# Expert blocks of one or two parts of 128 slots in place of blocks of 256, in a two-layer language model tower

## The chip, the cores and the metric

The kernel runs on one core of a Trainium2 chip. The metric is the device time of one execution in microseconds (us). The core has a matrix engine (TensorE, in the profile PE, with its weight loads shown apart as PEld), a vector engine (DVE), a scalar engine (ACT), GpSimd (POOL), a queue engine that issues transfers (SP), and 16 DMA engines.

## The reference, cut to what matters

4096 tokens (2 sequences of 2048) pass through an embedding, attention, a mixture of experts (MoE), a second attention and a quantized MLP. The change lies in the mixture of experts: 8 experts, each token goes to its best two, all in float32, width 256, inner width 816.

```python
scores = softmax(xf @ gate_w.T + gate_b)            # [4096, 8]
top_w, top_idx = top_k(scores, 2);  top_w /= top_w.sum(-1)
for e in range(8):                                  # w_e is 0 where the token didn't choose e
    h = silu((xf @ gp_w[e].T + gp_b[e]) * (xf @ up_w[e].T + up_b[e]))   # [*, 816]
    y += w_e[:, None] * (h @ down_w[e].T + down_b[e])
```

The kernel gathers the rows that chose an expert, so 8192 rows (two for each token) have to pass an expert's weights.

## The kernel before, in words

Stages follow each other with a barrier between: embedding, attention "A", `moe_layer`, attention "B", the MLP "F". In `moe_layer` three stages bear names: `gate` (tiles `Mg_`), `route` (`Mr_`), `experts` (`Me_`).

`route` gives each of the 8192 (token, expert) pairs a slot. An expert's slots begin at a multiple of `BLOCK` = 256, so that a block holds rows of one expert alone. The number of blocks is fixed when the kernel is built, at the largest that any routing could need: `BLOCKS` = (8192 + 8*255)//256 = 39. DVE does nearly all of it as one chain: `Chain.step` makes each operation wait for the one before. First come the best two experts, then how many tokens each expert has (`upto`), how many blocks (`blocks`), where they begin (`base`), the slot of each pair (`pos`, `slots`), and the expert of each block (`block_rows`). Then a loop over the pairs turns slots into the table `slot_token` (which token lies in a slot): DVE makes two one-hot tiles for each 128 pairs, PE multiplies them into `ps_slot` (L1507, L1509, L1529).

`experts` runs over the 39 blocks, three buffers in a ring (`R` = 3, `b.slot` = block modulo 3). For a block b:

- POOL waits until the down projection of the block three before is done (`down_done`), copies the indices, and starts three indirect DMAs: two of 128 rows of the block's tokens (L1595), one of the expert's whole weights, 128 x 5102 floats = 2.61 MB (L1597).
- PE `turn_rows`: transposes the rows to [256 features, slots] (L1611); ACT copies them to `rows_t`.
- PE `step`: for each of seven parts m of the inner width (`FT` = 7, the last of 48) the up and gate products, `ps_h[bank]` [128, 2, 256 slots] (L1641). The weights are the stationary operand, the block's slots the moving one: 26 matmuls, which the profile records as 52, each with a weight load of its own. Three banks of PSUM go round: part m waits until `prod` of part m-3 is made (`prod_out`).
- ACT: `gated` = gate product + bias (L1673), and `hid` = silu(prod) of the part before (L1664). DVE: `prod` = (up + bias) * gated (L1702).
- At m = 2 (`DOWN_AT`) PE puts in the down projection of the block before (L1622: here the hidden values of 128 slots are stationary, 256 columns of weights move, 7 parts for each of the two groups `SUBS` of 128 slots, 28 records), and the transposes of the block after. So the down projection of block b starts when b's seven parts and parts 0 and 1 of b+1 are through PE, and waits for the last `hid` of b.
- DVE copies the result out of PSUM (L1692), SP stores it (L1717).

`every_block` writes the first block and the last two out, and runs a loop of three blocks for those between. Attention "B" gathers each token's two results from `slot_out` by `slots`.

Of the kernel before, what the change touches and what calls it, by code (L numbers as in the profile page):

```python
# [40 lines left out]
BLOCK = 256  # L41

BLOCKS = (2 * TOKENS + EXPERTS * (BLOCK - 1)) // BLOCK
# [1342 lines left out]
def route(nc, logits, weight, slots, slot_token, block_rows, tag):  # L1386
# [6 lines left out]
    with ExitStack() as ctx:  # L1393
        sb, pm, sem = alloc(nc, ctx, tag)
        E3 = [128, TILES, EXPERTS]
        NS = BLOCKS * SUBS
        prob, z, tie, eq, pick1, pick2, chosen = (sb(n, E3, F32) for n in (
            "prob", "z", "tie", "eq", "pick1", "pick2", "chosen"))
        totals, upto, pos, hit = (sb(n, E3, F32) for n in ("totals", "upto", "pos", "hit"))
# [8 lines left out]
        fill = sb("fill", [128, EXPERTS, TOKENS // BLOCK], F32)  # L1408
        full = sb("full", [128, EXPERTS, TOKENS // BLOCK], F32)
        blocks, ends, base = (sb(n, [128, EXPERTS], F32) for n in ("blocks", "ends", "base"))  # L1410
        block_no = sb("block_no", [128, BLOCKS, EXPERTS], F32)
        past = sb("past", [128, BLOCKS, EXPERTS], F32)
        expert = sb("expert", [128, BLOCKS], F32)
# [15 lines left out]
        def _(pool):  # L1429
# [3 lines left out]
            nc.gpsimd.iota(fill[:], pattern=[[0, EXPERTS], [BLOCK, TOKENS // BLOCK]], base=0, channel_multiplier=0, **io).then_inc(consts, 1)  # L1433
            nc.gpsimd.iota(block_no[:], pattern=[[1, BLOCKS], [0, EXPERTS]], base=0, channel_multiplier=0, **io).then_inc(consts, 1)
# [5 lines left out]
        def _(dve):  # L1440
            dve.wait_ge(consts, 6)
# [36 lines left out]
            count = upto[:, TILES - 1, :].unsqueeze(2).to_broadcast([128, EXPERTS, TOKENS // BLOCK])  # L1478
# [13 lines left out]

            do(v.tensor_tensor(past[:], block_no[:], ends[:].unsqueeze(1).to_broadcast([128, BLOCKS, EXPERTS]), ALU.is_ge))
            do(v.tensor_reduce(expert[:], past[:], AX.X, ALU.add))
            do(v.tensor_scalar(expert[:], expert[:], float(EXPERTS - 1), 128.0, ALU.min, ALU.mult))
# [44 lines left out]
def experts(nc, rows_in, table, slot_token, block_rows, slot_out, ident, tag):  # L1540

    with ExitStack() as ctx:
# [28 lines left out]
        assert BLOCKS % R == 0  # L1571
# [5 lines left out]
        def every_block(eng, step):  # L1577

            step(Turn(R, 0, 0), False)
            with eng.Fori(0, BLOCKS // R - 1) as i:  # L1580
                for c in range(1, R + 1):
                    step(Turn(R, i, c), False)
            for c in range(BLOCKS - R + 1, BLOCKS):
                step(Turn(R, 0, c), c == BLOCKS - 1)

        @block.gpsimd
        def _(pool):
            def step(b, last):
# [3 lines left out]
                nc.gpsimd.tensor_copy(which[s][:, 1:1 + SUBS], slot_token[:, bass.ds(b.n * SUBS, SUBS)])  # L1592
                pool.drain()
                for j in range(SUBS):
# [8 lines left out]
        def _(pe):  # L1603
            nc.tensor.nop().then_inc(down_done, R)

            def turn_rows(b):
                pe.wait_ge(x_in[b.slot], b.fills * 16 * SUBS)
                pe.wait_ge(copied, b.n + 1)
                for j in range(SUBS):
# [5 lines left out]
            def down(b):  # L1615
# [3 lines left out]
                for j in range(SUBS):  # L1619
# [7 lines left out]
            def step(b, last):  # L1627
                s = b.slot
# [21 lines left out]
        def _(act):  # L1650
# [4 lines left out]
            def copy_rows(b):  # L1655
                act.wait_ge(turned, b.n + 1)
                nc.scalar.copy(rows_t[b.slot][:], ps_t[:]).then_inc(copied, 1)

            def silu(b, m):
                at, size = PARTS[m]  # L1660
# [3 lines left out]
                nc.scalar.activation(hid[b.slot][at:at + size, m, :], prod[bank(b, m)][at:at + size, :], ACT.Silu).then_inc(hid_out, 1)  # L1664

            def step(b, last):
# [376 lines left out]
```

## Time and profile before

| | |
|---|---|
| median of 3 runs | 4395.75 us (4395.52 to 4397.98) |
| profiled execution: its time / its span | 4400.33 / 4398.5 us |
| mean granted TensorE clock, share of full speed | 0.956 |
| PE busy | 4074.7 us (93%) |
| DVE busy / ACT busy | 3252.7 (74%) / 2706.8 us (62%) |
| stage `route`, from its first POOL operation to the next stage | 1662.7 to 1726.0 us |
| stage `experts`, from its first matmul with weights to the last copy | 1740.2 to 2463.9 us |

How to read it: the stages come one after another, so the change can only act within `route` and `experts`, some 790 of 4400 us, and through what stands at their ends. Times in rows are us from the start of the span. The profiled execution took 4.6 us more than the median of the runs. A matmul's record runs on past the start of the next, so the time of a stream of equal matmuls is read from starts, not from durations.

### The profile page before, as it was taken

The numbers are of one execution on the slowest core, as the hardware profiler recorded it, in microseconds if no ns is written. First come the engines' busy times: TensorE is split into PE (matmuls) and PEld (weight loads), VectorE is DVE, ScalarE is ACT, GpSimd is POOL, SyncE is SP. The second block draws the span as 40 slices with busy tenths as digits, with TensorE's granted clock in tenths as the row PEclk, the third lists the DMA queues.
The fourth block names the chain that finished last, engine by engine and source line by source line (L and its number), as shares of the span: only waits on it lengthen the run. The fifth ranks groups of instructions, "written<-read, shape, count | busy, mean of one in ns | idle before, by whom it ended". The sixth has DMA issues, their size and how long they took to land. (4 is left out here: it accounts for less than half of the span.)

```text
span 4398.5 us, 87686 instructions
## 1 busy us (share of the span) xinstructions
PE 4074.7 (93%) x34580; PEld 1924.0 (44%) x34580; DVE 3252.7 (74%) x4011; ACT 2706.8 (62%) x5191; POOL 435.8 (10%) x785
## 2 busy tenths in 40 slices
PE   7789999999999976999999567999999999998898
PEld 5323333333333355888888432333333333334565
DVE  6789999999999745222222377999999999993998
ACT  4368888888888831333333224888888888885121
POOL 4000000000000001111111330000000000000000
PEclk9789999999999985999999788999999999999999
DMA  3311111111111021544444241111111111101000
GB/s 108 105 43 39 34 42 39 34 42 39 33 43 39 15 87 58 192 169 168 169 169 166 81 134 51 44 36 41 44 35 42 43 36 42 43 22 54 9 14 16
DMA packets 171770, 288.03 MB, mean 65 GB/s; under 512 B 74451, under 2 KB 127526, under 8 KB 166438
## 3 DMA queue, kind: packets, MB, share of 16 engines
q1 hardware_dynamic: 156950, 156.47, 12.1%
q0 software_dynamic: 14480, 126.79, 8.2%
q8 instruction: 242, 3.96, 0.4%
q14 instruction: 98, 0.80, 0.1%
HBM read 229.13 MB, written 53.22 MB: 64 GB/s over the span
## 5 line engine op out<-in xcount | busy, mean ns | idle before, releaser
L1109 DVE TENSOR_REDUCE A_tile_max<-A_ps_max 128x1 f32<-128x1024 f32 x1024 | 1205.3, 1219 | 125.2 <-PE A_ps_max L920 96.5
L1109 DVE TENSOR_REDUCE B_tile_max<-B_ps_max 128x1 f32<-128x1024 f32 x1024 | 1205.2, 1219 | 124.3 <-PE B_ps_max L920 98.1
L1087 ACT ACTIVATE B_probs<-B_ps_s 128x512 f32<-128x512 f32 x2048 | 1110.1, 596 | 200.1 <-PE B_ps_s L938 178.4
L1087 ACT ACTIVATE A_probs<-A_ps_s 128x512 f32<-128x512 f32 x2048 | 1110.1, 596 | 199.6 <-PE A_ps_s L938 177.9
L938 PE MATMUL B_ps_s<-B_q_rows,B_k_rows 105*32 105x512 bf16 x8192 | 628.6, 382 | 17.9 <-ACT B_probs L1087 10.3
L938 PE MATMUL A_ps_s<-A_q_rows,A_k_rows 99*32 99x512 bf16 x8192 | 628.4, 382 | 17.1 <-ACT A_probs L1087 10.3
L1702 DVE SCALAR_TENSOR_TENSOR Me_prod<-Me_ps_h,Me_wts,Me_gated 128x256 f32<-128x256 f32 (+1 forms) x273 | 132.4, 485 | 573.9 <-ACT Me_gated L1673 556.0
L952 PE MATMUL B_ps_o<-B_probs,B_v_ones 128*32 128x512 f32 x4096 | 533.2, 595 | 10.1 <-ACT B_out_t L1093 7.2
L952 PE MATMUL A_ps_o<-A_probs,A_v_ones 128*32 128x512 f32 x4096 | 533.0, 595 | 10.1 <-ACT A_out_t L1093 7.3
L1641 PE MATMUL Me_ps_h<-Me_rows_t,Me_wts 128*128 128x256 f32 (+1 forms) x2028 | 446.7, 381 | 7.8 <-DMA Me_wts<-in_experts,Me_which 7.8
L918 PE MATMUL B_ps_max<-B_k_rows,B_q_rows 54*128 54x512 bf16 x1024 | 397.1, 433 | 39.3 <-DVE B_tile_max L1109 36.8
L918 PE MATMUL A_ps_max<-A_k_rows,A_q_rows 48*128 48x512 bf16 x1024 | 400.3, 437 | 31.0 <-DVE A_tile_max L1109 25.6
L1641 PEld LDWEIGHTS Me_ps_h<-Me_rows_t,Me_wts 128*128 128x128 f32 (+1 forms) x2028 | 382.5, 190 | 60.7 <-DMA Me_wts<-in_experts,Me_which 8.2
L920 PE MATMUL A_ps_max<-A_low_half 48*128 48x512 bf16 x1024 | 401.2, 437 | 0.0
L920 PE MATMUL B_ps_max<-B_low_half 54*128 54x512 bf16 x1024 | 397.3, 433 | 0.0
L938 PEld LDWEIGHTS B_ps_s<-B_q_rows,B_k_rows 105*32 105x32 bf16 x8192 | 176.9, 95 | 471.4 <-ACT B_probs L1087 284.8
L938 PEld LDWEIGHTS A_ps_s<-A_q_rows,A_k_rows 99*32 99x32 bf16 x8192 | 177.0, 95 | 470.3 <-ACT A_probs L1087 285.3
L918 PEld LDWEIGHTS B_ps_max<-B_k_rows,B_q_rows 54*128 54x128 bf16 x1024 | 139.2, 141 | 354.7 <-issue 198.3
L918 PEld LDWEIGHTS A_ps_max<-A_k_rows,A_q_rows 48*128 48x128 bf16 x1024 | 139.7, 141 | 350.6 <-issue 199.2
L1673 ACT ACTIVATE Me_gated<-Me_ps_h,Me_wts 128x256 f32<-128x256 f32 (+1 forms) x273 | 128.9, 472 | 234.6 <-PE Me_ps_h L1641 231.1
L1622 PE MATMUL Me_ps_y<-Me_wts,Me_hid 128*128 128x256 f32 (+1 forms) x1092 | 265.0, 390 | 1.5 <-ACT Me_hid L1664 1.5
L1622 PEld LDWEIGHTS Me_ps_y<-Me_wts,Me_hid 128*128 128x128 f32 (+1 forms) x1092 | 197.9, 189 | 62.4 <-issue 38.8
(321 smaller groups left out, 3410.5 us busy)
## 6 DMA issues: line engine op xcount, KB each, us to landing
M_slot_out<-Me_outs SPq DMA_DIRECT2D x39, 256.0 KB
A_q_rows<-A_parts_q SPq DMA_DIRECT2D x128, 64.0 KB
A_k_rows<-A_parts_k SPq DMA_DIRECT2D x64, 128.0 KB
A_spread<-A_all_inv SPq DMA_DIRECT2D x128, 64.0 KB, 2.0
B_q_rows<-B_parts_q SPq DMA_DIRECT2D x128, 64.0 KB
B_k_rows<-B_parts_k SPq DMA_DIRECT2D x64, 128.0 KB
B_spread<-B_all_inv SPq DMA_DIRECT2D x128, 64.0 KB, 2.0
A_parts_q<-A_low_half SPq DMA_DIRECT2D x24, 256.0 KB, 2.6
```

The costliest lines, as they stand in the source:

```text
L918: nc.tensor.matmul(pair[0], q[0:KX_ALL, t:SEQ:KT], k[0:KX_ALL, 2 * m * 512:(2 * m + 1) * 512], start=True, stop=True)
L920: nc.tensor.matmul(pair[1], low[64:64 + KX_ALL, t:SEQ:KT], low[64:64 + KX_ALL, SEQ + m * 512:SEQ + (m + 1) * 512], start=True, stop=True). ...
L938: m = nc.tensor.matmul(ps_s[x % 3][c:c + 32, :], k_rows[h.slot][0:KM, kt * 128 + c:kt * 128 + c + 32], q_rows[h.slot][0:KM, qb * 512:(qb + ...
L952: m = nc.tensor.matmul(ps_o[32 * qb:32 * qb + 32, :], v_ones[h.slot][:, kt, :], probs[:, n, :], start=kt == 0, stop=kt == KT - 1)
L1087: nc.scalar.activation(probs[:, n % PROBS, :], ps_s[bank_turn(h, n) % 3][:], ACT.Exp, scale=scale).then_inc(exp_done, 1)
L1109: nc.vector.tensor_reduce(tile_max[:, h.slot % 2, n // QB, n % QB // MW:n % QB // MW + 1], ps_max[p % 2][:].rearrange("p a n -> p (a n)"), ...
L1622: mm = nc.tensor.matmul(ps_y[b.slot][:, j, :], hid[b.slot][k, m, j * 128:(j + 1) * 128], wts[b.slot][k, DOWN + m * DIM:DOWN + (m + 1) * DI ...
L1641: mm = nc.tensor.matmul(ps_h[bank(b, m)][0:width, x, :], wts[s][:, c:c + width], rows_t[s][:, k, :], start=k == 0, stop=k == HALVES - 1)
L1673: nc.scalar.activation(gated[bank(b, m)][at:at + size, :], ps_h[bank(b, m)][0:size, int(m < FT - 1), :], ACT.Identity, bias=wts[b.slot][0: ...
L1702: nc.vector.scalar_tensor_tensor(prod[bank(b, m)][rows_of, :], ps_h[bank(b, m)][rows_of, 0, :], wts[b.slot][rows_of, UPB + m:UPB + m + 1], ...
```

## The change

Slots are counted in parts of 128. An expert's parts are taken two at a time into blocks of two parts (28 such blocks in all, `PAIRED`), and an odd last part, or what doesn't fit, goes into a block of one part (15, `SINGLE`). At most 71 parts can be needed (`PARTS_MAX`), so 43 blocks are run. In the ring of three, `slot` 0 and 1 hold large blocks and slot 2 a small one; the last block, alone at its place, is small. `experts` works on `subs(b) * 128` slots: a small block has one gather of rows, half as many transposes, the same number of up and gate matmuls with half the moving columns, and half of the down projection. The weights are loaded for each block as before. `route` has to find for each expert the pairs, the odd part, and two bases, and for each block its expert out of two lists.

```diff
-BLOCK = 256
-BLOCKS = (2 * TOKENS + EXPERTS * (BLOCK - 1)) // BLOCK
+PART = 128
+BLOCK = 2 * PART
+PARTS_MAX = (2 * TOKENS + EXPERTS * (PART - 1)) // PART
+PAIRED = (2 * TOKENS // PART - EXPERTS) // 2
+SINGLE = PARTS_MAX - 2 * PAIRED
+BLOCKS = PAIRED + SINGLE
...
-            do(v.tensor_reduce(blocks[:], full[:], AX.X, ALU.add))
-            do(v.tensor_tensor_scan(ends[:], ones[:, 0:EXPERTS], blocks[:], 0.0, ALU.mult, ALU.add))
-            do(v.tensor_tensor(base[:], ends[:], blocks[:], ALU.subtract))
+            do(v.tensor_reduce(parts[:], full[:], AX.X, ALU.add))
+            do(v.tensor_reduce(pairs[:], full[:].rearrange("p e (k j) -> p e k j", j=2)[:, :, :, 1], AX.X, ALU.add))
+            do(v.scalar_tensor_tensor(single[:], pairs[:], -2.0, parts[:], ALU.mult, ALU.add))
+            do(v.tensor_tensor_scan(pair_ends[:], ones[:, 0:EXPERTS], pairs[:], 0.0, ALU.mult, ALU.add))
+            do(v.tensor_tensor_scan(single_ends[:], ones[:, 0:EXPERTS], single[:], 0.0, ALU.mult, ALU.add))
+            do(v.tensor_tensor(base[:], pair_ends[:], pairs[:], ALU.subtract))
...
-            do(v.tensor_tensor(pos[:], pos[:], base[:].unsqueeze(1).to_broadcast(E3), ALU.add))
+            do(v.tensor_tensor(odd[:], pos[:], each(paired), ALU.is_ge))
+            do(v.tensor_tensor(odd[:], odd[:], each(odd_base), ALU.mult))
+            do(v.tensor_tensor(pos[:], pos[:], each(base), ALU.add))
+            do(v.tensor_tensor(pos[:], pos[:], odd[:], ALU.add))
...
+        def subs(b):
+            return 1 if b.slot == 2 or lone(b) else 2
...
-                for j in range(SUBS):
+                for j in range(subs(b)):
                     nc.gpsimd.indirect_dma_start(rows[s][:, j, :], None, rows_in, bass.IndirectOffsetOnAxis(
...
-                            mm = nc.tensor.matmul(ps_h[bank(b, m)][0:width, x, :], wts[s][:, c:c + width],
-                                                  rows_t[s][:, k, :], start=k == 0, stop=k == HALVES - 1)
+                            mm = nc.tensor.matmul(ps_h[bank(b, m)][0:width, x, 0:n], wts[s][:, c:c + width],
+                                                  rows_t[s][:, k, 0:n], start=k == 0, stop=k == HALVES - 1)
...
-                nc.scalar.activation(hid[b.slot][at:at + size, m, :], prod[bank(b, m)][at:at + size, :], ACT.Silu).then_inc(hid_out, 1)
+                nc.scalar.activation(hid[b.slot][at:at + size, m, 0:n], prod[bank(b, m)][at:at + size, 0:n], ACT.Silu).then_inc(hid_out, 1)
```

Here n is `subs(b) * PART`; ACT's `gated`, DVE's `prod` and the copies are cut to n slots in the same way.

On PE, at the end of the program, where the last three blocks of before and the last three of after are written out, before has (`Me_ps_h` up and gate, `Me_ps_y` down, `Me_ps_t` transposes; the last number is the moving columns, a row of x16 is the parts 2 to 5):

```order
L1641 MATMUL Me_ps_h<-Me_rows_t,Me_wts 128x256 x8
L1622 MATMUL Me_ps_y<-Me_wts,Me_hid 128x256 x14
L1611 MATMUL Me_ps_t<-ident,Me_rows 128x128 x4
L1641 MATMUL Me_ps_h<-Me_rows_t,Me_wts 128x256 x16
L1641 MATMUL Me_ps_h<-Me_rows_t,Me_wts 112x256 x2
L1641 MATMUL Me_ps_h<-Me_rows_t,Me_wts 128x256 x8
L1622 MATMUL Me_ps_y<-Me_wts,Me_hid 128x256 x14
```

and after, from part 2 of the last large block on:

```order
L1696 MATMUL Me_ps_h<-Me_rows_t,Me_wts 128x256 x16
L1696 MATMUL Me_ps_h<-Me_rows_t,Me_wts 112x256 x2
L1696 MATMUL Me_ps_h<-Me_rows_t,Me_wts 128x128 x8
L1677 MATMUL Me_ps_y<-Me_wts,Me_hid 128x256 x14
L1666 MATMUL Me_ps_t<-ident,Me_rows 128x128 x2
L1696 MATMUL Me_ps_h<-Me_rows_t,Me_wts 128x128 x16
L1696 MATMUL Me_ps_h<-Me_rows_t,Me_wts 112x128 x2
L1696 MATMUL Me_ps_h<-Me_rows_t,Me_wts 128x128 x8
L1677 MATMUL Me_ps_y<-Me_wts,Me_hid 128x256 x7
```

The order of the work is the same. A small block has as many up and gate matmuls with 128 columns each, and 7 instead of 14 down; the down projection of a large block that a small one follows stands behind only two short parts.

On DVE, in `route`, behind the running counts `upto`, before has:

```order
L1479 TENSOR_TENSOR Mr_full<-Mr_upto,Mr_fill 128x128
L1480 TENSOR_REDUCE Mr_blocks<-Mr_full 128x8
L1481 SCALAR_TENSOR_TENSOR Mr_ends<-Mr_ones,Mr_blocks 128x8
L1482 TENSOR_TENSOR Mr_base<-Mr_ends,Mr_blocks 128x8
L1483 TENSOR_SCALAR Mr_base<-Mr_base 128x8
L1485 TENSOR_TENSOR Mr_pos<-Mr_upto,Mr_totals 128x256
```

and after the chain goes on at the same place with (7 of its 14 rows ahead of `pos`):

```order
L1497 TENSOR_TENSOR Mr_full<-Mr_upto,Mr_fill 128x256
L1498 TENSOR_REDUCE Mr_parts<-Mr_full 128x8
L1499 TENSOR_REDUCE Mr_pairs<-Mr_full 128x8
L1500 SCALAR_TENSOR_TENSOR Mr_single<-Mr_pairs,Mr_parts 128x8
L1501 SCALAR_TENSOR_TENSOR Mr_pair_ends<-Mr_ones,Mr_pairs 128x8
L1502 SCALAR_TENSOR_TENSOR Mr_single_ends<-Mr_ones,Mr_single 128x8
L1503 TENSOR_TENSOR Mr_base<-Mr_pair_ends,Mr_pairs 128x8
```

Between `upto` and the loop over pairs, the chain has 16 more operations than before: 8 of 8 columns, one more reduction of `full` (which is 256 wide instead of 128), 3 of 256 columns on `odd` and `pos`, and 4 on `past_odd` and `expert` (two 344 wide, two 43 wide). Its blocks count 43 in place of 39, so `past` is 344 wide, not 312. The one-hot tile `high_hot` is 71 columns wide, not 78.

## Rows read from the trace of the kernel before

**Rows 1.** The page: the span.

```profile
span 4398.5 us, 87686 instructions
```

**Rows 2.** Windows: start:end, length, busy (count) by engine, clock, DMA share, GB/s.

```profile
1625.00:1632.00 7.00, 7.00 (x35) 7.00 (x35) 2.94 (x8) 1.52 (x3) 0.00 (x0) 0.50 0.46 152
1662.70:1726.00 63.30, 38.88 (x132) 33.23 (x132) 50.77 (x185) 1.67 (x2) 1.81 (x6) 0.50 0.00 0
1740.20:2463.90 723.70, 721.45 (x3272) 595.30 (x3272) 155.78 (x312) 244.27 (x585) 120.11 (x188) 1.00 0.45 165
```

**Rows 3.** Timeline of PE, one block of `experts`: start, us, engine, line.

```profile
2004.57 11.39 PE L1641 MATMUL Me_ps_h<-Me_rows_t,Me_wts 128*128 128x256 f32 x52
2015.80 6.79 PE L1622 MATMUL Me_ps_y<-Me_wts,Me_hid 128*128 128x256 f32 x28
2022.52 0.66 PE L1611 MATMUL Me_ps_t<-ident,Me_rows 128*128 128x128 f32 x4
2023.02 11.39 PE L1641 MATMUL Me_ps_h<-Me_rows_t,Me_wts 128*128 128x256 f32 x52
```

**Rows 4.** Timeline of weight loads in `gate`.

```profile
1623.85 3.54 PEld L1360 LDWEIGHTS Mg_ps_g<-Mg_gw,Mg_rows_t 128*128 128x128 f32 x16
1627.13 1.76 PEld L1348 LDWEIGHTS Mg_ps_t<-ident,Mg_rows 128*128 128x128 f32 x8
```

**Rows 5.** Timeline of PE in the MLP.

```profile
4116.84 0.82 PE L1893 MATMUL Fm_ps_t<-ident,Fm_hid 128*128 128x128 f32 x6
```

**Rows 6.** Timeline of PE in the loop of `route`.

```profile
1696.31 4.59 PE L1529 MATMUL Mr_ps_slot<-Mr_high_hot,Mr_low_hot 128*128 128x78 f32 x16 [0.16 <-DVE Mr_high_hot L1509]
1701.06 4.59 PE L1529 MATMUL Mr_ps_slot<-Mr_high_hot,Mr_low_hot 128*128 128x78 f32 x16 [0.17 <-DVE Mr_high_hot L1509]
```

**Rows 7.** Timeline of ACT and DVE in the block of rows 3.

```profile
2010.06 0.47 ACT L1673 ACTIVATE Me_gated<-Me_ps_h,Me_wts 128x256 f32<-128x256 f32 x1 [0.95 <-PE Me_ps_h L1641]
2010.68 0.48 DVE L1702 SCALAR_TENSOR_TENSOR Me_prod<-Me_ps_h,Me_wts,Me_gated 128x256 f32<-128x256 f32 x1 [1.24 <-ACT Me_gated L1673]
...
2012.65 0.47 ACT L1673 ACTIVATE Me_gated<-Me_ps_h,Me_wts 48x256 f32<-48x256 f32 x1
...
2013.27 0.49 DVE L1702 SCALAR_TENSOR_TENSOR Me_prod<-Me_ps_h,Me_wts,Me_gated 48x256 f32<-48x256 f32 x1 [0.37 <-ACT Me_gated L1673]
2013.79 0.41 ACT L1664 ACTIVATE Me_hid<-Me_prod 48x256 f32<-48x256 f32 x1 [0.24 <-DVE Me_prod L1702]
```

**Rows 8.** Timeline, the last down projection.

```profile
2456.28 6.90 PE L1622 MATMUL Me_ps_y<-Me_wts,Me_hid 128*128 128x256 f32 x28 [1.53 <-ACT Me_hid L1664]
```

**Rows 9.** Timeline of POOL, and landing times of weights and of rows.

```profile
2004.34 0.19 POOL L1591 COPY Me_which<-M_block_rows 128x1 int32 x1 [13.64 <-PE Me_ps_y L1622]
...
2008.24 0.95 POOL L1597 DMA_INDIRECT Me_wts<-in_experts,Me_which  x1 [0.30 <-issue]
...
DMA to landing us min/median/max: 9.4/9.9/12.3
...
DMA to landing us min/median/max: 2.6/2.8/5.0
```

**Rows 10.** Timeline of DVE in `route`.

```profile
1678.43 0.29 DVE L1480 TENSOR_REDUCE Mr_blocks<-Mr_full 128x8 f32<-128x128 f32 x1
1678.75 0.17 DVE L1481 TENSOR_TENSOR_SCAN Mr_ends<-Mr_ones,Mr_blocks 128x8 f32<-128x8 f32 x1
1678.96 0.17 DVE L1482 TENSOR_TENSOR Mr_base<-Mr_ends,Mr_blocks 128x8 f32<-128x8 f32 x1
...
1679.36 0.42 DVE L1485 TENSOR_TENSOR Mr_pos<-Mr_upto,Mr_totals 128x256 f32<-128x256 f32 x1
1679.82 0.42 DVE L1486 TENSOR_TENSOR Mr_pos<-Mr_pos,Mr_ps_rank 128x256 f32<-128x256 f32 x1
...
1682.99 0.48 DVE L1493 TENSOR_TENSOR Mr_past<-Mr_block_no,Mr_ends 128x312 f32<-128x312 f32 x1
1683.51 0.48 DVE L1494 TENSOR_REDUCE Mr_expert<-Mr_past 128x39 f32<-128x312 f32 x1
```

More of the change, by code:

```diff
@@ L1407, in route @@
         before = sb("before", [128, 128], F32)
-        fill = sb("fill", [128, EXPERTS, TOKENS // BLOCK], F32)
-        full = sb("full", [128, EXPERTS, TOKENS // BLOCK], F32)
-        blocks, ends, base = (sb(n, [128, EXPERTS], F32) for n in ("blocks", "ends", "base"))
+        fill = sb("fill", [128, EXPERTS, FILLS], F32)
+        full = sb("full", [128, EXPERTS, FILLS], F32)
+        parts, pairs, single, pair_ends, single_ends, paired, base, odd_base = (sb(n, [128, EXPERTS], F32) for n in (
+            "parts", "pairs", "single", "pair_ends", "single_ends", "paired", "base", "odd_base"))
         block_no = sb("block_no", [128, BLOCKS, EXPERTS], F32)
         past = sb("past", [128, BLOCKS, EXPERTS], F32)
+        past_odd = sb("past_odd", [128, BLOCKS, EXPERTS], F32)
+        expert_odd = sb("expert_odd", [128, BLOCKS], F32)
         expert = sb("expert", [128, BLOCKS], F32)
@@ L1491, in _ @@
                 do(v.tensor_copy(slots[:, :, k], slot_f[k][:]))
[L1493 removed]
+            of_blocks = lambda x: x[:].unsqueeze(1).to_broadcast([128, BLOCKS, EXPERTS])
+            do(v.tensor_tensor(past[:], block_no[:], of_blocks(pair_ends), ALU.is_ge))
+            do(v.tensor_tensor(past_odd[:], block_no[:], of_blocks(single_ends), ALU.is_ge))
             do(v.tensor_reduce(expert[:], past[:], AX.X, ALU.add))
+            do(v.tensor_reduce(expert_odd[:], past_odd[:], AX.X, ALU.add))
+            do(v.tensor_tensor(expert[:], expert[:], expert_odd[:], ALU.add))
+            do(v.scalar_tensor_tensor(expert[:], past[:, :, EXPERTS - 1], -float(EXPERTS), expert[:], ALU.mult, ALU.add))
             do(v.tensor_scalar(expert[:], expert[:], float(EXPERTS - 1), 128.0, ALU.min, ALU.mult))
@@ L1570, in experts, with lone, part, rows_due @@
         DOWN_AT = 2
-        assert BLOCKS % R == 0
+        assert PAIRED == 2 * (SINGLE - 1)
+        def lone(b):
+            return isinstance(b.turn, int) and b.c == BLOCKS - 1
+        def subs(b):
+            return 1 if b.slot == 2 or lone(b) else 2
+        def part(b):
+            turn = b.turn + b.c // R
+            if lone(b):
+                return PARTS_MAX - 1
+            return turn + 2 * PAIRED if b.slot == 2 else turn * 4 + 2 * b.slot
+        def rows_due(b):
+            if lone(b):
+                return 16 * (2 * (SINGLE - 1) + 1)
+            return b.fills * 16 * subs(b)
         def bank(b, m):
@@ L1582, in every_block @@
                     step(Turn(R, i, c), False)
-            for c in range(BLOCKS - R + 1, BLOCKS):
+            for c in range(BLOCKS - R, BLOCKS):
                 step(Turn(R, 0, c), c == BLOCKS - 1)
@@ L1606, in turn_rows @@
             def turn_rows(b):
-                pe.wait_ge(x_in[b.slot], b.fills * 16 * SUBS)
+                pe.wait_ge(x_in[b.slot], rows_due(b))
                 pe.wait_ge(copied, b.n + 1)
-                for j in range(SUBS):
+                for j in range(subs(b)):
                     for f in range(HALVES):
@@ L1618, in down @@
                 pe.wait_ge(outs_out, b.n + 1)
-                for j in range(SUBS):
+                for j in range(subs(b)):
                     for m, (at, size) in enumerate(PARTS):
@@ L1656, in copy_rows @@
                 act.wait_ge(turned, b.n + 1)
-                nc.scalar.copy(rows_t[b.slot][:], ps_t[:]).then_inc(copied, 1)
+                n = subs(b) * PART
+                nc.scalar.copy(rows_t[b.slot][:, :, 0:n], ps_t[:, :, 0:n]).then_inc(copied, 1)
             def silu(b, m):
-                at, size = PARTS[m]
+                (at, size), n = PARTS[m], subs(b) * PART
                 act.wait_ge(prod_out, b.n * FT + m + 1 + R)
```

50 lines of the change are left out of this document (33 added, 17 removed).

## The prediction

> **What bounds the kernel now.** First the page: the span is 4398.5 us [rows 1], and the stages lie one behind another. Then the windows of the two stages that the change touches. In `route` (63.3 us) DVE is busy for 50.8 us, the clock of PE is granted at 0.50 (1.2 GHz), and PE is not what is waited for: DVE's operations form one chain. In `experts` (723.7 us) PE is busy for 721.5 us at a granted clock of 1.00 (2.4 GHz), while DVE has 155.8 and ACT 244.3 us of work and the DMA engines 0.45 of their time [rows 2]. So in `experts` PE alone sets the end.
>
> Then the timeline of PE for one block. The reader is to see starts: the up and gate records begin at 2004.57, the down projection at 2015.80, the transposes at 2022.52, and the next block's at 2023.02 [rows 3]. A block takes 18.45 us: 11.23 for 52 records (0.216 each), 6.72 for 28 down, 0.50 for 4 transposes. There is no gap in it, so 39 blocks give 719.6 us, and the window of 723.7 us holds only the start and the tail besides.
>
> **The change part by part.**
>
> *The large blocks* keep every instruction. 28 of them take 28 * 18.45 = 516.6 us.
>
> *A small block* has 52 up and gate records with 128 moving columns. This shape isn't in the trace, and it is the number that decides, since each record still has its load of 128x128 weights. Four readings bound it:
> - The moving part. Records of 256 columns start 0.216 us apart, 512 cycles of 2.4 GHz and 2 to 3 ns more, so 128 columns need 0.107 + 0.0025 = 0.109 us, if the load isn't longer.
> - The load. In `gate` 16 loads for matmuls with only 8 moving columns take from 1623.85 to 1627.13, 0.205 us each [rows 4], at clock 0.50 [rows 2]. At full clock that is 0.103 us, just under 0.107, so it fits beneath a short matmul.
> - Both together, for transposes. Six transposes of 128x128 floats, each with a load, take 0.82 us [rows 5]. A record of 256 columns lasts 11.39 - 51 * 0.216 = 0.37 us, 128 columns less are 0.107 less, so the last of the six takes 0.27 and the five ahead of it (0.82 - 0.27) / 5 = 0.110 us each.
> - Both together, for real matmuls, from above. In `route` 16 records of 78 columns repeat every 4.75 us [rows 6], 0.297 us each at half clock, and DVE is what they wait for. That is 0.148 us at full clock, for a pace that DVE sets.
>
> I take 0.110, by the transposes, the nearest in shape: 52 * 0.110 = 5.72 us. The down projection of a small block has half the records in the same shape: 3.36 us. Two transposes take 0.25 us. The sum is 9.33 us, against 9.22 for half a block. 15 small blocks take 140.0 us, all 43 take 656.6 us, and the difference to 719.6 is **-63.0 us**.
>
> The first reading is worth weighing against a rule. In the stream of rows 3 a load (0.103 us by rows 4) and a matmul of 0.213 us share 0.216 us, so the load lies wholly beneath the matmul of the same full array. The Trainium skill, "TensorE: Matmul & The Clock Gate", section "What overlaps and what doesn't", says that a weight load overlaps with matmuls in flight only when the row groups differ. By it the two would add up, and this trace's 0.216 us disagrees. Its section "Back-to-back issue gap" says that the pace of load and matmul pairs is set by both, and that short ones under-count if the load is left out; what that would do here is the rival of serial loads below.
>
> *ACT and DVE beneath a small block.* Its parts follow each other every 8 * 0.110 = 0.88 us on PE. Part m waits for `prod` of part m-3. In a large block `gated` starts 0.3 us after PE is through a part (the last part ends at 2015.80 - 16 * 0.216 = 2012.34, `gated` starts at 2012.65), `prod` starts 0.62 us later and takes 0.48 [rows 3, 7]. These 1.4 us, not yet shortened for half the columns, lie beneath the two parts between, 1.76 us, so that by this loop PE never waits, with 0.36 us to spare. I take nothing for it.
>
> *A new short wait.* The down projection of a large block now stands behind two short parts, 1.76 us, where it stood behind 3.46. The last `hid` of a block ends at 2013.79 + 0.41 = 2014.20, 1.86 us after PE was through the last part [rows 7]. In the tail, where nothing else delays it, the down projection starts after 1.53 us of idle time [rows 8], counted from the end of a record that lasts 0.16 longer than its share: 1.7 us. So PE waits 0 to 0.15 us at each of the 14 passages from large to small. I take 0.1: **+1.4 us**. What is queued behind it on PE are the next block's transposes and parts, which move by as much.
>
> *The weights.* There are 43 loads instead of 39. POOL's copy starts when the down projection is done, and its weight DMA 3.9 us later (2004.34 to 2008.24); the weights land 9.9 us after that at the median, 12.3 at worst [rows 9]. So a buffer is filled 13.8 us (at worst 16.2) after it came free. The tightest case is the second large block's buffer. It comes free within the small block, and until its next use there lie the small block's transposes (0.5) and last 36 records (4.0), 11.2 of the next large block, the small block's down projection (3.4) and 0.5 of transposes: 19.6 us. It is hidden with 3.4 to 5.8 us to spare. The shortest distance between two releases is 4.5 + 16 * 0.216 + 3.4 = 11.3 us, longer than one transfer of 9.9, so no queue builds up. The rows (2.8 us to land) are needed within those 11.3 us and are issued ahead of the weights. One gather less for each small block saves nothing, since POOL waits anyway. Cost 0; cover gone, it is the rival below.
>
> *The tail.* The last block is small: its copy (0.3 us less, half of DVE's columns), its store and the shorter last steps give about **-0.6 us**.
>
> *`route`.* Of the chain's new operations 8 are 8 columns wide, at 0.21 us from start to start (1678.75 to 1678.96), 1.7 us. Three of 256 columns take 0.46 each (1679.36 to 1679.82), 1.4 us. The extra reduction is 0.32, and `full` and `parts` at double width add 0.13 each, 0.6 together. `past_odd` and `expert_odd` at 344 columns are 0.52 + 0.03 each, 1.1; two of 43 columns at about 0.22, 0.4; the wider `past` 0.1 [rows 10]. Sum 5.3 us, nothing beside it. POOL's constants ahead of the chain grow by about 0.4 us (more columns at the rate of DVE's or a little slower, an estimate). The loop's `high_hot` is 7 columns narrower, 7 ns on each of 64, -0.4 us. Together **+5.3 us**.
>
> The slots lie elsewhere in `slot_out`, but attention "B" gathers as many rows. The sum is -63.0 + 1.4 - 0.6 + 5.3 = **-56.9 us**. Made against the profiled execution (its time is 4.6 us above the median, span 4398.5) the span would be 4341.6 us; against the median, 4395.75 - 56.9 = **4338.9 us**.
>
> **The rivals.**
> - *The short parts run slower than their matmuls*, because the load sets more than 0.110 (0.103 leaves it 4 ns), or because ACT's and DVE's loop of three banks is late (ACT also has `hid` of the part before in its queue, so that up to 0.41 us can come on top of the 1.4, which makes 1.8 against 1.76). At the 0.148 us of rows 6 a small block takes 2.0 us more, 15 of them 30; half of that is the likelier size. Time 4345 to 4369 us. For it: margins of 4 ns and 0.36 us. Against it: rows 5.
> - *Loads and short matmuls don't overlap* (the other side). The pace would be 0.107 + 0.103 = 0.210 us, so 52 records take 10.9 us, a small block 14.5, 5.2 more than forecast: +78 us, **4417 us, slower**. It decides from a pace of 0.110 + 56.9 / (15 * 52) = 0.183 us on. Against it: rows 3, where they overlap at double width, and rows 5.
> - *The weights come late.* From a landing time of 9.9 + 5.8 = 15.7 us on, each turn of three blocks loses the excess. At 19.8 us, double the median, 14 turns lose 4.1 each: -56.9 + 57, no change, 4396 us. Against it: in `experts` the DMA engines are busy 0.45 of the time [rows 2], and 43 loads in 657 us make 0.54 of it.
>
> **How the numbers follow.** Forecast as summed, 4333 to 4345 us: 0.76. Slower short parts, 4345 to 4369: 0.17. Late weights: 0.03. Serial loads: 0.04. The first two are faster: 0.93; the third is the same, 0.03; the fourth slower, 0.04. Less than 0.2%, 8.8 us, can't be told from no change. The range from 4333 (no waits at the passages, a cheaper `route`) to 4358 leaves out the two rare cases and the upper end of the second. Within the likeliest case alone it is 4333 to 4345.
>
> **What would show it.** In the profile after, the stage `experts` is about 661 us long and PE busy for nearly all of it; 52 records of a small block start within 5.7 us; the wait of `Me_ps_y` on `Me_hid` appears 14 times at about 0.1 us; PE doesn't wait for `Me_wts` beyond the first block; `route` is 5 us longer. A PE wait on `Me_prod` in small blocks, or loads spaced by 0.15 us or more, would make the prediction wrong, and so would a wait for weights at the start of the blocks of slot 1.

## The result and the profile after

The change is faster. Its median is 4344.83 us (4 runs, 4344.33 to 4345.83), against 4396.86 us for the kernel before (4 runs, 4395.52 to 4400.66), 52.0 us or 1.2% less. The ratio is 0.9881, with a 95% interval of 0.9863 to 0.9898. The forecast was 4338.9 us, in a range of 4333 to 4358.

First the page of the kernel after, and the windows of its two stages, to be set beside [rows 1, 2]:

```profile
span 4344.1 us, 88211 instructions
```

```profile
1662.60:1730.50 67.90, 38.83 (x132) 33.23 (x132) 55.21 (x200) 1.69 (x2) 2.13 (x9) 0.50 0.00 0
1745.90:2411.60 665.70, 663.26 (x3368) 555.29 (x3368) 151.75 (x344) 243.79 (x645) 118.48 (x193) 1.00 0.52 192
```

`experts` is 665.7 us long where it was 723.7, and PE is still busy for all but 2.4 us of it. `route` has 55.2 us of DVE work where it had 50.8, and its last DVE operation, the copy of `slot_token`, starts at 1730.26 where it started at 1724.71. The DMA engines went from 0.45 to 0.52 of their time.

Then PE over one turn of three blocks, the counterpart of [rows 3] (start, us, engine, line, operation, count):

```profile
2050.04 0.44 PE L1666 MATMUL Me_ps_t<-ident,Me_rows 128*128 128x128 f32 x2
2050.32 9.72 PE L1696 MATMUL Me_ps_h<-Me_rows_t,Me_wts 128*128 128x256 f32 x52
2060.08 6.89 PE L1677 MATMUL Me_ps_y<-Me_wts,Me_hid 128*128 128x256 f32 x28
2066.91 0.65 PE L1666 MATMUL Me_ps_t<-ident,Me_rows 128*128 128x128 f32 x4
2067.40 7.63 PE L1696 MATMUL Me_ps_h<-Me_rows_t,Me_wts 128*128 128x128 f32 x52
2074.86 3.38 PE L1677 MATMUL Me_ps_y<-Me_wts,Me_hid 128*128 128x256 f32 x14
2078.17 0.66 PE L1666 MATMUL Me_ps_t<-ident,Me_rows 128*128 128x128 f32 x4
2078.66 11.39 PE L1696 MATMUL Me_ps_h<-Me_rows_t,Me_wts 128*128 128x256 f32 x52
2089.89 6.79 PE L1677 MATMUL Me_ps_y<-Me_wts,Me_hid 128*128 128x256 f32 x28
2096.61 0.44 PE L1666 MATMUL Me_ps_t<-ident,Me_rows 128*128 128x128 f32 x2
```

The reader is to see three things. A row of 52 up and gate records joins the last parts of one block to the first two of the next, so that each of the three is mixed. The stretch with large parts alone, 2078.66 to 2089.89, takes 11.23 us, as before. The stretch from 2067.40 to 2074.86 is 36 short records and 16 long ones: 7.46 - 16 * 0.216 = 4.00 us for 36, **0.111 us a record**. The stretch from 2050.32 to 2060.08 is 36 long and 16 short ones: 7.78 + 1.78 = 9.56 us of work in 9.76 us, so 0.20 us of waiting; and the down projection behind it takes 6.83 us until the transposes where it otherwise takes 6.72. A whole turn takes 46.57 us. Less two large blocks (36.90) and the 0.31 us just named, a small block costs 9.36 us: 5.77 for its 52 up and gate records, 3.31 down (2074.86 to 2078.17), 0.28 for two transposes (2050.04 to 2050.32).

Why the down projection waits is seen on ACT, DVE and PEld at the same passage:

```profile
2059.01 0.49 DVE L1760 SCALAR_TENSOR_TENSOR Me_prod<-Me_ps_h,Me_wts,Me_gated 48x256 f32<-48x256 f32 x1 [0.37 <-ACT Me_gated L1730]
2059.53 0.41 ACT L1720 ACTIVATE Me_hid<-Me_prod 48x256 f32<-48x256 f32 x1 [0.24 <-DVE Me_prod L1760]
...
2060.07 2.46 PEld L1677 LDWEIGHTS Me_ps_y<-Me_wts,Me_hid 128*128 128x128 f32 x12 [0.23 <-issue]
```

The large block's last `hid` ends at 2059.94. The first load of the down projection starts at 2060.07, together with its matmul; where nothing waits, that load starts 0.21 us ahead of the matmul. The two short parts are through at 2059.88 (2050.32 + 9.56), so `hid` is 0.06 us late; 0.14 more pass until the first record of the down projection, whose load can't begin before `hid` is there; and the down projection itself is 0.11 longer. These three make the 0.31 us. The profile puts the idle time down to "issue", not to `Me_hid`, so that the wait that was forecast doesn't appear by name in the list of waits.

DVE in `route`, beside [rows 10]:

```profile
1679.55 0.17 DVE L1500 SCALAR_TENSOR_TENSOR Mr_single<-Mr_pairs,Mr_parts 128x8 f32<-128x8 f32 x1
1679.76 0.17 DVE L1501 TENSOR_TENSOR_SCAN Mr_pair_ends<-Mr_ones,Mr_pairs 128x8 f32<-128x8 f32 x1
...
1682.77 0.42 DVE L1514 TENSOR_TENSOR Mr_odd<-Mr_pos,Mr_paired 128x256 f32<-128x256 f32 x1
1683.23 0.42 DVE L1515 TENSOR_TENSOR Mr_odd<-Mr_odd,Mr_odd_base 128x256 f32<-128x256 f32 x1
...
1687.42 0.52 DVE L1525 TENSOR_TENSOR Mr_past_odd<-Mr_block_no,Mr_single_ends 128x344 f32<-128x344 f32 x1
```

Each new operation costs what its like cost before: 0.21, 0.46 and 0.55 us from start to start. From the first operation of the stage on POOL to the first one-hot tile there are 28.80 us (1662.61 to 1691.41), before 23.18. The loop over pairs, from there to `slot_token`, takes 38.85 us, before 38.84.

### The profile page after: what moved, and what is told of

Read it like the earlier page. It is cut to its first block and busy times, and to the rows that moved or that the text cites. A ratio compares the mean times of both kernels' runs of the same rounds, so it can differ in the third digit from the quotient of the medians.

```text
span 4344.1 us, 88211 instructions
## 1 busy us (share of the span) xinstructions
PE 4017.8 (92%) x34676; PEld 1883.7 (43%) x34676; DVE 3251.8 (75%) x4059; ACT 2706.4 (62%) x5251; POOL 435.5 (10%) x793
## 3 DMA queue, kind: packets, MB, share of 16 engines
q1 hardware_dynamic: 156118, 155.55, 12.2%
## 5 line engine op out<-in xcount | busy, mean ns | idle before, releaser
L1760 DVE SCALAR_TENSOR_TENSOR Me_prod<-Me_ps_h,Me_wts,Me_gated 128x256 f32<-128x256 f32 (+3 forms) x301 | 130.6, 438 | 523.4 <-ACT Me_gated L1730 505.3
L1696 PE MATMUL Me_ps_h<-Me_rows_t,Me_wts 128*128 128x256 f32 (+3 forms) x2236 | 411.4, 344 | 7.9 <-DMA Me_wts<-in_experts,Me_which 7.9
L1696 PEld LDWEIGHTS Me_ps_h<-Me_rows_t,Me_wts 128*128 128x128 f32 (+1 forms) x2236 | 363.2, 191 | 47.0 <-DMA Me_wts<-in_experts,Me_which 8.3
L1730 ACT ACTIVATE Me_gated<-Me_ps_h,Me_wts 128x256 f32<-128x256 f32 (+3 forms) x301 | 129.6, 435 | 197.8 <-PE Me_ps_h L1696 181.6
L1677 PE MATMUL Me_ps_y<-Me_wts,Me_hid 128*128 128x256 f32 (+1 forms) x994 | 242.3, 390 | 1.9 <-ACT Me_hid L1720 1.3
L1677 PEld LDWEIGHTS Me_ps_y<-Me_wts,Me_hid 128*128 128x128 f32 (+1 forms) x994 | 179.2, 189 | 57.1 <-issue 35.8
```

Source lines behind the costliest of these rows:

```text
L1677: mm = nc.tensor.matmul(ps_y[b.slot][:, j, :], hid[b.slot][k, m, j * 128:(j + 1) * 128], wts[b.slot][k, DOWN + m * DIM:DOWN + (m + 1) * DI ...
L1696: mm = nc.tensor.matmul(ps_h[bank(b, m)][0:width, x, 0:n], wts[s][:, c:c + width], rows_t[s][:, k, 0:n], start=k == 0, stop=k == HALVES - 1)
L1730: nc.scalar.activation(gated[bank(b, m)][at:at + size, 0:n], ps_h[bank(b, m)][0:size, int(m < FT - 1), 0:n], ACT.Identity, bias=wts[b.slot ...
L1760: nc.vector.scalar_tensor_tensor(prod[bank(b, m)][rows_of, 0:n], ps_h[bank(b, m)][rows_of, 0, 0:n], wts[b.slot][rows_of, UPB + m:UPB + m + ...
```

## The experiments

Theory 1 was the forecast's: the gain is the time of the moving columns of short up and gate records on PE, since loads lie beneath them; what is given back is bare DVE work in `route` and a short wait at each passage from a large block to a small one. The rivals: the gain comes from less work elsewhere, with the short records bound by their loads; the additions are hidden; the transfers aren't what makes room for it.

All medians of a group below are beside runs of the kernel before on the same chip (4397.56 us for the first four kernels, 4400.08 for the next three, 4398.87 for the last two).

**The changed kernel again**, as a yardstick.

> The changed kernel itself, as the yardstick for the three that run beside it, which differ from it by 3 to 8 us. Both theories expect what was measured before: 52 us less than the kernel before (ratio 0.988), with turns of three blocks of 46.57 us on the matrix engine.

Measured: 4344.84 us (4343.27 to 4348.91), ratio 0.9882 (0.9866 to 0.9899). In its profile a turn takes 46.58 us and the stages have the same lengths within 0.1 us. But `route` began at 1660.22, not at 1662.61: over the eleven profiles of this study it began between 1659.6 and 1665.3. That time belongs to the stages ahead, which no kernel here changes. A difference of 2 us between two medians is therefore read from the stage's own length.

**The down projection one part later in small blocks.**

```diff
-        DOWN_AT = 2
+        down_at = lambda b: 3 if b.slot == 2 or lone(b) else 2
...
-                    if m == DOWN_AT:
+                    if m == down_at(b):
```

(ACT's copy of the rows and DVE's `finish` move with it.)

> The changed kernel with the down projection of the block before put in ahead of part 3, not part 2, within small blocks alone. Theory 1 (the matrix engine waits at the passage from a large to a small block, because the last hid of the large block isn't ready after two short parts): in the profile of the changed kernel part records plus down start take 9.76 us where 36 * 0.216 + 16 * 0.1112 = 9.56 are worth of work, and the down projection with what follows takes 6.83 instead of 6.72, 0.31 us in all. Behind three short parts (2.67 us) the hid is ready (1.86 us), so a turn goes from 46.57 to about 46.26 us and the time falls by 14 * 0.31 = 4.3 us. Rival (the 0.31 us is a cost of the change of shape from 128 to 256 columns, or of loads that can't be taken ahead, whatever the wait): no change within 1 us, since the change of shape stays.

Measured: 4341.57 us (4340.64 to 4342.58), 3.3 less than the changed kernel; ratio to the kernel before 0.9872 (0.9856 to 0.9889). PE in its profile, one turn:

```profile
2046.28 0.44 PE L1666 MATMUL Me_ps_t<-ident,Me_rows 128*128 128x128 f32 x2
2046.56 10.61 PE L1696 MATMUL Me_ps_h<-Me_rows_t,Me_wts 128*128 128x256 f32 x60
2057.01 6.80 PE L1677 MATMUL Me_ps_y<-Me_wts,Me_hid 128*128 128x256 f32 x28
2063.74 0.66 PE L1666 MATMUL Me_ps_t<-ident,Me_rows 128*128 128x128 f32 x4
...
2092.56 0.44 PE L1666 MATMUL Me_ps_t<-ident,Me_rows 128*128 128x128 f32 x2
```

36 long and 24 short records take 10.45 us, 7.78 + 24 * 0.111, without a gap, and the down projection takes 6.73 us although it still follows short records. A turn takes 46.28 us, 0.29 less. From the first matmul of `experts` to the last copy there are 661.5 us, the changed kernel has 665.2. So the 0.31 us were a wait for `hid`, and no cost of the change of shape.

**Small blocks with 256 moving columns.**

```diff
-                            mm = nc.tensor.matmul(ps_h[bank(b, m)][0:width, x, 0:n], wts[s][:, c:c + width],
-                                                  rows_t[s][:, k, 0:n], start=k == 0, stop=k == HALVES - 1)
+                            mm = nc.tensor.matmul(ps_h[bank(b, m)][0:width, x, :], wts[s][:, c:c + width],
+                                                  rows_t[s][:, k, :], start=k == 0, stop=k == HALVES - 1)
```

> The changed kernel, but in small blocks the up and gate matmuls move 256 columns, of which the upper 128 are zeros or the rows of an older block and are not used. Everything else of a small block stays short: gathers, transposes, silu, products, half a down projection. Theory 1 (the gain is the time of the moving columns of short up and gate records, since loads lie beneath them): 15 blocks * 52 * (0.216 - 0.1115) = 81.5 us more, less the 4.3 of the passage waits, about 4422 us, slower than the kernel before by 25. Rival (the gain comes from fewer rows gathered, copied and stored, or from half of the down projections, with the up and gate records bound by their loads): within 15 us of the changed kernel.

Measured: 4423.93 us (4423.19 to 4425.00), ratio 1.0056 (1.0039 to 1.0073): slower than the kernel before, and 79 us above the changed one. The run with 96 columns below, on the same chip, took 4344.74, so that the columns are worth 79 us, more than the whole gain: the change pays only with them. They aren't its only saving, though. By the rows above, up and gate take 5.77 us in a small block where a large one takes 11.23, and the shorter down projection and transposes of a small block take 3.59 us where a large block's take 7.22, some 54 us in 15 blocks; and the four blocks more than before cost 4 * 18.45 = 74 us. Less 54, with the 5.8 us more in `route` (below), that is some 25 us, and 24 were measured here. Up and gate columns (-82), down projections and transposes (-54) and four more blocks (+74) are the -62.5 us of `experts` together. No run takes the 54 us away by themselves.

**96 and 64 columns.** The up and gate products of the last 32 or 64 slots of small blocks are left out, so these two compute less than the reference.

```diff
-                s, n = b.slot, subs(b) * PART
+                s, n = b.slot, 96 if subs(b) == 1 else BLOCK
```

> The changed kernel, but in small blocks the up and gate matmuls move 96 columns instead of 128; the products of the last 32 slots of such a block are left out (what stands in the banks from before is used). It asks what sets the 0.1115 us of a short record. Theory 1 (at 128 columns the moving part and the weight load are about equal, 0.107 and 0.103 us, and below that the load is the floor): a record stays at 0.103 to 0.109 us, the time falls by 52 * 15 * 0.003 to 0.008, 2 to 7 us. Rival (the moving columns alone set it, the load is shorter than it seems): 0.085 us a record, 52 * 15 * 0.027 = 21 us less, unless the three banks hold it at 0.7 us a part, which then shows as waits for the products.

> The changed kernel, but in small blocks the up and gate matmuls move 64 columns, with the products of the other 64 slots of such a block left out. After the 96 columns gave 36 records and 16 long ones in 7.44 us, 0.1107 us a record, against 0.1113 at 128: theory 1 (the load is the floor) says 0.1107 again at 64, and a time within 3 us of the 96 columns. Rival (something else holds the part at 0.885 us, such as the ring of three banks: then the parts after the down projection, where the banks are free, would run faster than the later ones): the same pace in the stretch, but uneven, or any pace below 0.105 us.

Measured: 4344.74 us (4342.07 to 4346.06) with 96 columns, no change. The one run with 64 columns gave 4346.91 us. PE in the small blocks, 96 columns first, then 64:

```profile
2063.97 7.60 PE L1696 MATMUL Me_ps_h<-Me_rows_t,Me_wts 128*128 128x96 f32 x52
2071.41 3.38 PE L1677 MATMUL Me_ps_y<-Me_wts,Me_hid 128*128 128x256 f32 x14
```

```profile
2067.96 7.59 PE L1696 MATMUL Me_ps_h<-Me_rows_t,Me_wts 128*128 128x64 f32 x52
2075.39 3.38 PE L1677 MATMUL Me_ps_y<-Me_wts,Me_hid 128*128 128x256 f32 x14
```

7.44 and 7.43 us, less 16 long records: 0.1107 and 0.1104 us a record, against 0.111 with 128 columns. Half the columns gain 0.001 us, where 0.103 to 0.109 us were expected with 96. That the columns aren't what holds the pace doesn't yet show that the load is; a fixed cost of each record would look the same. Four of the 36 short records tell them apart, those of the last part of a block, whose stationary side is 112 columns and not 128. First the records with 128, then these four, with 64 moving columns:

```profile
2068.13 3.29 PE L1696 MATMUL Me_ps_h<-Me_rows_t,Me_wts 128*128 128x64 f32 x28
2071.48 0.56 PE L1696 MATMUL Me_ps_h<-Me_rows_t,Me_wts 128*112 128x64 f32 x4
```

and the same in the changed kernel, with 128:

```profile
2067.62 3.29 PE L1696 MATMUL Me_ps_h<-Me_rows_t,Me_wts 128*128 128x128 f32 x28
2070.97 0.60 PE L1696 MATMUL Me_ps_h<-Me_rows_t,Me_wts 128*112 128x128 f32 x4
```

From the start of the first row to the start of the second there are 30 records in both (28 of them in the row), and 3.35 us: 0.112 us a record, whether 64 or 128 columns move. The four narrow ones follow every 0.098 us with 64 (0.56 less the last one's own 0.262, over three steps) and every 0.109 with 128 (0.60 less 0.273). So with 64 columns the pace goes with the width of the stationary side: it is the weight load. With 128 columns a full record is bound by its load of 0.112 us, and where the load is narrower the matmul shows with 0.109: the kernel stands 0.003 us from the point where the two are equal. The averages 0.111, 0.1107 and 0.1104 differ by the four narrow records alone.

It isn't the ring of banks that holds the pace. `gated` follows at even steps from the first part behind the down projection on, where all banks are free:

```profile
2070.00 0.37 ACT L1730 ACTIVATE Me_gated<-Me_ps_h,Me_wts 128x128 f32<-128x128 f32 x1 [0.32 <-DVE Me_prod L1760]
...
2070.89 0.37 ACT L1730 ACTIVATE Me_gated<-Me_ps_h,Me_wts 128x128 f32<-128x128 f32 x1 [0.33 <-DVE Me_prod L1760]
...
2071.78 0.37 ACT L1730 ACTIVATE Me_gated<-Me_ps_h,Me_wts 128x128 f32<-128x128 f32 x1 [0.33 <-DVE Me_prod L1760]
```

That is 0.89 us a part, 8 * 0.112. The view names DVE as the releaser, since the product of the part before ends 0.02 us ahead. But the kernel lets a `gated` wait for its own part's matmuls and for the product of three parts before, so what came last was PE. PE too waits for the product of three parts before only: here the first part's product ended at 2069.98, and the part that needs it begins at 2070.59.

**All parts as small blocks.** 71 blocks of one part, the ring of three as it was (`subs` is 1, `part(b)` is `b.n`, no pairs in `route`).

> All 71 parts as blocks of one part: 71 blocks, no pairs, the same ring of three. On the matrix engine a block would take 9.37 us, 71 of them 665 us, the same as now. Theory 1 (the weights are hidden only because large blocks give them time): a buffer is filled 13.8 us after it came free and by this ring has 2 * 9.37 - 1.78 - 3.31 = 13.6 us, and GpSimd issues the next gather of rows only when the weights before have landed, so that a block takes at least 9.9 + 1.3 us, more like 11.5 to 12.5; the stage takes 816 to 890 us and the time is about 4500 to 4570 us. Rival (transfers overlap each other and the matrix engine stays the bound): within 15 us of the changed kernel.

Measured: 4525.47 us (4520.95 to 4529.45), ratio 1.0284 (1.0266 to 1.0301). The list of waits in 740 us of `experts` has two long ones, which in the whole stage of the changed kernel are 94.0 us and, once at the start, 7.9 us:

```profile
POOL Me_rows L1639 <- issue: 378.1, 63, 9.3
...
PE Me_ps_h L1685 <- DMA Me_wts<-in_experts,Me_which: 86.3, 52, 3.7
```

POOL's timeline shows the cycle:

```profile
2036.67 0.94 POOL L1641 DMA_INDIRECT Me_wts<-in_experts,Me_which  x1 [0.30 <-issue]
2040.23 0.18 POOL L1635 COPY Me_which<-M_block_rows 128x1 int32 x1 [2.62 <-PE Me_ps_y L1666]
...
2047.62 0.97 POOL L1639 DMA_INDIRECT Me_rows<-M_rows,Me_which  x1 [7.07 <-issue]
2048.89 0.94 POOL L1641 DMA_INDIRECT Me_wts<-in_experts,Me_which  x1 [0.30 <-issue]
```

The indices are ready at 2040.4, but the next gather is issued at 2047.62, 10.95 us after the weights before were issued. Such a transfer takes 9.7 us to land at the median. What holds the gather is seen in the trace's records of POOL: the kernel has a `drain` between the copy of the indices and the first gather (`pool.drain()`), and it starts at 2040.35 and lasts 6.53 us, until 2046.88; the weights ahead had landed at 2046.76. All 71 drains that last over 1 us in this stage end 0.12 us after the weights ahead of them have landed. So in this kernel a gather goes out only when the weights ahead of it are there, because of its own `drain`; whether the queue would hold it back without one isn't shown, since every gather of a new block stands behind a drain in all runs. The DMA engines are busy for 0.65 of these 740 us. A block takes about 10.95 + 1.27 = 12.2 us, however short its work. 71 of these would be 866 us; the stage went from 1747.3 to 2592.7, 845 us, since some cycles are shorter. With this `drain`, the two large blocks of each turn are what pays for the small one's weights. A ring of small blocks without it wasn't run.

**The experts of the blocks found on GpSimd**, beside the loop over pairs. Eight DVE operations (`past` to `block_rows`) leave the chain.

```diff
+            pool.wait_ge(chained, marks["ends"])
+            for x, ends in ((past, pair_ends), (past_odd, single_ends)):
+                do(g.tensor_tensor(x[:], block_no[:], of_blocks(ends), ALU.subtract))
+                do(g.tensor_scalar(x[:], x[:], 0.0, None, ALU.is_ge))
...
+            do(g.tensor_scalar(block_rows[:], expert[:], lane[:], None, ALU.add))
```

> The changed kernel with the operations that find each block's expert (past, past_odd, expert, block_rows) moved from the chain on the vector engine to GpSimd, beside the loop over pairs; GpSimd does comparison as a subtraction and a comparison with 0, and sums by halves. Theory 1 (route's chain on the vector engine lies bare on the path, each operation at its price): 1686.87 to 1690.06, 3.2 us, leave the path, and nothing waits for GpSimd, which has the 37 us of the loop for some 15 us of work; 3.2 us less. Rival (the added route operations are partly hidden, or GpSimd beside the vector engine slows the loop): less than 1.5 us saved, or slower, with the vector engine's operations in the loop longer than 0.35 and 0.26 us.

Measured: 4343.39 us (4339.51 to 4345.97), ratio 0.9875 (0.9858 to 0.9891). By the medians it can't be told from the changed kernel. By the stage's own length, first POOL operation to first one-hot tile, it takes 27.61 us (1663.55 to 1691.16) instead of 28.80: of 3.2 us taken out 1.2 were won, as the rival had it (less than 1.5), but lost in the chain and not in the loop. The timeline of DVE and POOL shows where the rest went:

```profile
1683.73 0.56 DVE L1500 TENSOR_TENSOR Mr_odd<-Mr_pos,Mr_paired 128x256 f32<-128x256 f32 x1
1684.10 1.13 POOL L1548 TENSOR_SCALAR Mr_past<-Mr_past 128x344 f32<-128x344 f32 x1
1684.33 0.57 DVE L1501 TENSOR_TENSOR Mr_odd<-Mr_odd,Mr_odd_base 128x256 f32<-128x256 f32 x1
1684.93 0.43 DVE L1502 TENSOR_TENSOR Mr_pos<-Mr_pos,Mr_base 128x256 f32<-128x256 f32 x1
1685.32 0.91 POOL L1547 TENSOR_TENSOR Mr_past_odd<-Mr_block_no,Mr_single_ends 128x344 f32<-128x344 f32 x1
1685.39 1.11 DVE L1503 TENSOR_TENSOR Mr_pos<-Mr_pos,Mr_odd 128x256 f32<-128x256 f32 x1
```

The same operation of 256 columns takes 0.42 us with POOL idle and up to 1.11 with POOL at work. The conversion of `slot_f` behind them (128x32, one input) takes 0.50 and 0.36 us instead of 0.18, while the reductions stay at 0.42. The Trainium skill, "GPSIMD Engine Reference", section "Specifications", says that GpSimd's SBUF interfaces are shared with the vector engine, with contention for DVE instructions that have two SBUF inputs or run in a 2-port mode; this trace agrees for the operations of 256 columns, which have two inputs. The conversion has one, and no run here shows in which mode it ran.

**Both edits at once**, and then the same with POOL starting only when DVE's chain is done.

```diff
-            pool.wait_ge(chained, marks["ends"])
+            pool.wait_ge(chained, marks["low"])
```

> Both edits at once: the later down projection in small blocks and the experts of the blocks found on GpSimd. Theory 1: the two are independent, one in experts, one in route, so that they add up to 7.5 us less than the changed kernel. Rival: the sum of what the two give alone, whatever that is; if neither gives anything, none.

> The kernel with both edits (later down projection in small blocks, experts of the blocks on GpSimd), but GpSimd now starts when the vector engine's chain ahead of the loop is done. Beside GpSimd the chain's operations of 256 columns took up to 1.11 us instead of 0.42, so that of 3.2 us taken out only 1.2 were won. Theory 1 (the two engines get in each other's way, and in the loop, where the vector engine waits 0.36 us in each turn for the matrix engine, that costs less): the chain takes 25.6 us to the first one-hot tile instead of 28.8, the loop at most 1 us more, so 1 to 2 us less than the kernel with both edits, near 4339. Rival (the loop is as sensitive as the chain): the loop grows by 2 us or more and nothing is won over the kernel with both edits.

Measured: both 4340.68 us (4337.59 to 4341.60), ratio 0.9870 (0.9854 to 0.9887); with POOL in the loop 4337.81 us (4337.10 to 4339.42), ratio 0.9863 (0.9846 to 0.9879). The first is 4.2 us below the changed kernel by the medians, where 7.5 were forecast; the two edits alone gave 3.3 and 1.5, so that the rival, their sum as it is, holds within the 2 us that medians differ by. In the second the chain takes 25.61 us (1660.62 to 1686.23), so the whole 3.2 us are won, and the loop takes 38.81 us, as before. DVE's operations there are lengthened too:

```profile
1687.85 0.26 DVE L1520 TENSOR_SCALAR Mr_high_hot<-Mr_column,Mr_high 128x71 f32<-128x71 f32 x1
1688.03 0.93 POOL L1547 TENSOR_TENSOR Mr_past_odd<-Mr_block_no,Mr_single_ends 128x344 f32<-128x344 f32 x1
1688.24 0.81 DVE L1518 TENSOR_SCALAR Mr_low_hot<-Mr_column,Mr_low,Mr_token 128x128 f32<-128x128 f32 x1
```

0.81 us instead of 0.35, in the first two turns, as long as POOL is at work. I hadn't expected the loop to stay quite as short with that: in the first two turns PE and DVE have room for it, as they take 9.87 us to the start of the third, the same as in the changed kernel. What sets the length of the turns isn't shown. This is the fastest kernel of the study, 61 us below the kernel before and 7 below the changed one.

## Why the prediction was right, and where its steps missed

The sign and the size came out: 52.0 us less where 56.9 were forecast. The measured 4344.83 us lies at the upper edge of the likeliest case (4333 to 4345). The mechanism came out in the main (loads lie beneath the matmuls, and PE alone sets `experts`), with one reason, one wait and one small term wrong. Step by step, by the stages of the two profiled executions:

- *Large blocks unchanged.* 18.45 us before, 36.90 for two in the turn after. Right.
- *A small block.* 9.33 us forecast, 9.36 measured; -63.0 becomes -62.5. The pace of a short record was taken as 0.110 us, from the transposes, and is 0.111 on average (4.00 us for 36). The number was right, in part by luck, and the reason wrong: the load was put at 0.103 us and taken to lie beneath the matmul's 0.109. It is the load that sets the pace of a full record, at 0.112. The reading of [rows 4] was off to begin with: the next row's load starts only 0.07 us after the last of the 16, so the row's end has to be used, (3.54 - 0.333) / 15 = 0.214 us a load with 0.333 for one, and half of that is 0.107. Even so the half-clock row gives 0.005 too little. The first rival, that the load sets more than 0.110, is thus what happened, but by 0.002 us and not by the 0.019 or 0.038 at which it was priced.
- *The wait at the passage.* 0.1 us forecast, 0.31 measured, 4.3 us for 14 instead of 1.4. This term was mis-sized most. The 0.1 was the lateness of `hid` alone, 1.86 less 1.76 us, and of that only 0.06 came. Left out was what follows a wait: 0.14 us until the first record, as its load can't be taken ahead, and 0.11 more for the down projection.
- *ACT, DVE and the ring of banks.* Nothing, with 0.36 us to spare. No wait of PE for `prod` in the list of waits: right. The spare was about 0.6 us, since operations on half the columns are shorter (0.37 and 0.35 us in the small block instead of 0.47 and 0.48).
- *The weights.* Nothing. PE waited for `Me_wts` once, at the start, as before; landing took 9.8 us at the median. Right in its price. But "no queue builds up" missed: the small block's gather is held once in each turn, as its buffer comes free 11.3 us after the one before, whose weights need 3.9 + 9.9 us by the forecast's own numbers; the kernel's `drain` on POOL then lasts 2.0 to 4.2 us, in 13 turns. The spare of 3.4 to 5.8 us was worked out for another buffer; PE didn't wait for this one either. Without the large blocks the cover is gone.
- *`route`.* +5.3 forecast, +5.8 measured: 5.6 in the chain and in POOL's constants ahead of it, 0.2 between the stages. The loop's -0.4 for 7 fewer columns didn't come: 38.84 and 38.85 us, so that step was wrong: a narrower `high_hot` didn't shorten the turns, and a longer `low_hot` didn't lengthen them in the last experiment.
- *The tail.* -0.6 forecast: from the last copy to the next stage 3.29 us instead of 4.03, -0.7, and 0.2 less waiting for the last `hid`.
- *Not in the sum.* The first 16 records of the first block, where PE's clock is granted at 0.50 and rises while they run, took until the next transposes 6.30 us instead of 5.74. It is no effect of the change: in the other kernels that begin `experts` with the same code it lay between 4.95 and 6.55 us.

From these, -62.5 + 4.3 + 5.8 - 0.9 + 0.6 = -52.7 us. The spans differ by 54.4; the 1.7 us left lie outside the two stages, where executions of one kernel differ by more than that. Of the rivals, serial loads are excluded: a record of 128 columns is a matmul of 0.109 us and a load of 0.112, and the two together take 0.112. The Trainium skill, "TensorE: Matmul & The Clock Gate", section "What overlaps and what doesn't", has loads overlap only with matmuls of another row group; this trace disagrees.

## What to carry to other kernels

Padding to a smaller unit pays, in matmuls whose load stays whole, only down to the size where the moving columns are as long as the load of the stationary side: here 128 columns of float32 are just there, and with 64 the up and gate products would have given nothing more. Count the waits of a short step anew where it stands between a producer and its use: a slot of two short parts had to cover 1.84 us and had 1.78. And ask what each smaller unit still carries whole, here 2.61 MB of weights: this ring hides them as long as its longer members give the time, and with short blocks alone the kernel was 2.8% slower than before. There, look first at what the wait stands in: it was a `drain` of the kernel's own.

## What the runs showed of the hardware that was not expected

- The pace of float32 records with a 128x128 load was 0.112 us at 128, 96 and 64 moving columns, at a granted clock of 1.00. With 112 stationary columns it was 0.098 at 96 and 64 moving columns and 0.109 at 128. Loads with 8 moving columns at clock 0.50 followed every 0.214 us [rows 4]: twice the clock gave 1.91 times the pace of loads, not 2.
- Behind a wait, the down projection of 28 records took 6.83 us instead of 6.72, and its first record started 0.14 us after what it waited for.
- A DVE operation of 128x256 with two inputs took 0.42 us alone and 0.43 to 1.11 beside a POOL operation, most of them 0.56 or more; one of 128x128 with 0.35 us took up to 0.81, and a conversion of 128x32 with 0.18 up to 0.50. A reduction of 128x256 kept its 0.42.
- A `drain` on POOL ended 0.12 us after the 2.61 MB of weights issued ahead of it had landed, each of 71 times; the next gather went out 7 us after its indices were ready.
